# Attention scores of the first three units with K beside zeros over all 128 rows of TensorE

## What was changed

In units 0 to 2 the K of each head is copied into an array of its own, with zeros on the other head's 64 rows, and the score matmul takes all 128 rows of K and of Q. The zeros add nothing to the sums. There the triangle is added by one matmul of 128 rows in place of two of 64. K is copied by two ScalarE instructions, one for each head. In the other units K lies in the first of the two arrays and the work is as before. GpSimd writes the zeros at the start, and `zero_row`, the source of a zero fill, now lies in a buffer that is first used later.

```diff
+WIDE = 3
-        zero_row = sb("zero_row", [P, EMB])
-        kT = sb("kT", [P, SETS, SEQ])
+        kz = sb("kz", [P, SETS, 2, SEQ])
...
+        zero_row = hid[:, :, :].rearrange("p w c -> p (w c)")[:, 0:EMB]
...
+            for h in range(2):
+                nc.gpsimd.memset(kz[(1 - h) * HDIM:(2 - h) * HDIM, :, h, :], 0.0).then_inc(zeros, 1)
+                pool.wait_ge(zeros, h + 1)
...
+            def copy_qk(k, u, src):
+                s = u % SETS
+                if k == 0:
+                    nc.scalar.activation(qT[:, s, :], src, ACT.Copy).then_inc(qk_ready, 1)
+                elif u < WIDE:
+                    for h in range(2):
+                        d = slice(h * HDIM, (h + 1) * HDIM)
+                        ins = nc.scalar.activation(kz[d, s, h, :], src[d, :], ACT.Copy)
+                    ins.then_inc(qk_ready, 1)
+                else:
+                    if u < WIDE + SETS:
+                        act.wait_ge(zeros, 2)
+                    nc.scalar.activation(kz[:, s, 0, :], src, ACT.Copy).then_inc(qk_ready, 1)
...
-            def scores(h, s, i, at, lo, hi):
+            def scores(h, u, i, at, lo, hi):
+                s = u % SETS
+                if u < WIDE:
+                    return nc.tensor.matmul(ps[:, at + lo:at + hi], kz[:, s, h, P * i:P * (i + 1)], qT[:, s, P * i + lo:P * i + hi],
+                                            start=True, stop=lo > 0)
                 d = slice(h * HDIM, (h + 1) * HDIM)
-                return nc.tensor.matmul(ps[:, at + lo:at + hi], kT[d, s, P * i:P * (i + 1)], qT[d, s, P * i + lo:P * i + hi],
+                return nc.tensor.matmul(ps[:, at + lo:at + hi], kz[d, s, 0, P * i:P * (i + 1)], qT[d, s, P * i + lo:P * i + hi],
                                         start=True, stop=lo > 0)
-            def triangle(h, part, at):
+            def triangle(h, u, part, at):
+                if u < WIDE:
+                    return nc.tensor.matmul(ps[:, at:at + P], ident_bf[:, :], tri_bf[:, :], start=False, stop=True) if part == 0 else None
...
+                    pe.wait_ge(zeros, 2)
```

More of the change, by code:

```diff
@@ L226, in program @@
         consts, zero_row_set, list_zero, triangles = sem("consts"), sem("zero_row_set"), sem("list_zero"), sem("triangles")
+        zeros = sem("zeros")
         dve_step, pool_step, chain_step = sem("dve_step"), sem("pool_step"), sem("chain_step")
@@ L515, in copy_first_xnT @@
                     nc.scalar.activation(xnT[:, g * BANK:(g + 1) * BANK], ps[:, (4 + g) * BANK:(5 + g) * BANK], ACT.Copy).then_inc(xnT_ready, 1)
+            def copy_qk(k, u, src):
[11 more added lines that the diff above has]
+                    nc.scalar.activation(kz[:, s, 0, :], src, ACT.Copy).then_inc(qk_ready, 1)
             def copy_first(k):
                 act.wait_ge(proj_ready, k + 1)
-                nc.scalar.activation((qT, kT)[k][:, 0, :], ps[:, 2 * k * BANK:(2 * k + 2) * BANK], ACT.Copy).then_inc(qk_ready, 1)
+                copy_qk(k, 0, ps[:, 2 * k * BANK:(2 * k + 2) * BANK])
             act.wait_ge(consts, 1)
@@ L538, in copy @@
                     act.wait_ge(proj_ready, 2 * idx + "QK".index(kind) + 1)
-                    nc.scalar.activation((qT, kT)["QK".index(kind)][:, idx % SETS, :], place(use), ACT.Copy).then_inc(qk_ready, 1)
+                    copy_qk("QK".index(kind), idx, place(use))
                 elif kind == "N":
@@ L680, in item @@
                     pe.wait_ge(triangles, 4)
-                s = u % SETS
+                    pe.wait_ge(zeros, 2)
                 if n < 2 * BIG:
                     (h, i, _), = ITEM[n]
[L685 to L688, removed]
+                    scores(h, u, i, at, 0, BANK)
+                    triangle(h, u, 0, at)
+                    triangle(h, u, 1, at)
+                    scores(h, u, i, at, BANK, width(i)).then_inc(scores_ready, 1)
                 else:
+                    ins = None
                     for h, i, off in ITEM[n]:
-                        scores(h, s, i, at + off, 0, width(i))
+                        scores(h, u, i, at + off, 0, width(i))
                     for part in range(2):
                         for h, i, off in ITEM[n]:
-                            ins = triangle(h, part, at + off)
+                            ins = triangle(h, u, part, at + off) or ins
                     ins.then_inc(scores_ready, 1)
```

## The program it belongs to

```
xn = layernorm(x)
Q, K = xn @ WQ, xn @ WK                      # 16 heads of 64
scores = K Q^T / sqrt(64)                    # for each head and batch: 1024 x 1024
scores = triu(scores); where scores == 0: the lowest float
attn = softmax(scores)                       # only its diagonal is used below
v_down = diag(attn) * (xn @ WV_down)
s = xn + mean over heads of (v_down @ WV_up)
g = silu(top-2 of 16 experts' FFN of xn)
out = x + s * g
```

## Baseline

| | |
|---|---|
| time, median of 3 runs | 930.9 us (928.56 to 933.54) |
| profiled execution: its own time, its span | 929.77 us, 927.9 us |
| busy share of the span | TensorE 93%, VectorE 81%, ScalarE 71%, GpSimd 22% |
| granted TensorE clock, mean of the span | 0.957 |
| score matmuls (line 665) | 1536 instructions, 492.3 us busy |
| triangle matmuls (line 672) | 2 x 512 instructions, 89.2 and 89.1 us busy |

### Profiler output for the unedited kernel

The page is one execution under the profiler, slowest core; times in us unless marked ns, Lnnn a source line. Parts: engine busy times, 40 slices in busy tenths (PEclk is TensorE's granted clock), DMA queues, the critical chain, the costliest instruction groups (busy, mean ns, idle before and its releaser), DMA issues. The chain is left out here.

```text
span 927.9 us, 13573 instructions
## 1 busy us (share of the span) xinstructions
PE 862.9 (93%) x4289; PEld 462.6 (50%) x4290; DVE 748.8 (81%) x1624; ACT 662.4 (71%) x1359; POOL 201.9 (22%) x246
## 2 busy tenths in 40 slices
PE   3899699999999999999999999999999999999966
PEld 1463234444455556555555555545554444445544
DVE  7748989999887877777787778788898899888833
ACT  3558488989777677667676677888886888777722
POOL 1000088777000000000000000000035045554512
PEclk9679699999899999999999999999998999999978
DMA  9601112333223212222222211211122122211220
GB/s 324 197 1 46 47 46 71 99 98 98 77 64 88 72 69 46 69 70 91 47 69 69 91 24 47 70 46 47 47 63 75 46 81 80 80 69 36 69 69 23
DMA packets 117094, 67.72 MB, mean 73 GB/s; under 512 B 69408, under 2 KB 110368, under 8 KB 112672
## 3 DMA queue, kind: packets, MB, share of 16 engines
q1 hardware_dynamic: 112928, 58.47, 21.5%
q0 software_dynamic: 4096, 8.40, 2.9%
HBM read 16.52 MB, written 50.33 MB: 72 GB/s over the span
## 5 line engine op out<-in xcount | busy, mean ns | idle before, releaser
L665 PE MATMUL ps<-qT,kT 64*128 64x512 f32 (+3 forms) x1536 | 492.3, 543 | 22.2 <-DVE all_nmax L899 21.8
L608 ACT ACTIVATE ex<-masked,all_nmax 128x512 f32<-128x512 f32 (+7 forms) x512 | 391.3, 766 | 45.3 <-DVE all_nmax L899 41.3
L899 DVE CUSTOM_DVE_ANT_0 masked<-ps,zero_mark 128x512 f32<-128x512 f32 (+7 forms) x512 | 367.1, 751 | 12.2 <-DVE zero_mark L889 7.1
L889 DVE TENSOR_SCALAR zero_mark<-ps 128x896 bf16<-128x896 f32 (+4 forms) x224 | 213.4, 971 | 53.3 <-PE ps L665 47.2
L665 PEld LDWEIGHTS ps<-qT,kT 64*128 64x128 f32 x1536 | 171.5, 192 | 115.3 <-issue 54.8
L592 ACT ACTIVATE copied_sc<-ps 128x1024 bf16<-128x1024 f32 (+3 forms) x160 | 125.2, 784 | 103.5 <-PE ps L665 88.8
L889 DVE TENSOR_SCALAR zero_mark<-copied_sc 128x1024 bf16<-128x1024 bf16 (+3 forms) x160 | 65.3, 409 | 66.6 <-ACT copied_sc L592 66.0
L440 POOL TENSOR_TENSOR all_diag<-all_diag,all_esum 128x128 f32<-128x128 f32 (+1 forms) x5 | 2.1, 414 | 469.3 <-DMA all_diag<-exps_dram 469.3
L608 ACT ACTIVATION_READ_ACCUMULATOR ex<-masked,all_nmax 128x1 f32 x512 | 97.0, 189 | 0.0
L672 PEld LDWEIGHTS ps<-swapped_tri,swapped_ident 64*128 64x128 bf16 x512 | 39.5, 96 | 112.5 <-issue 107.6
L672 PE MATMUL ps<-tri_bf,ident_bf 64*128 64x128 bf16 x512 | 89.2, 220 | 0.0
(11 more groups left out here) (120 smaller groups left out, 633.2 us busy)
## 6 DMA issues: line engine op xcount, KB each, us to landing
exps_dram<-ex SPq DMA_DIRECT2D x32, 1024.0 KB, 3.9
routed_dram<-zero_row SPq DMA_DIRECT2D x1, 5120.0 KB, 26.3
xg<-routed_dram SPq DMA_DIRECT2D x10, 512.0 KB, 4.0
expert_out_dram<-shared SPq DMA_DIRECT2D x10, 512.0 KB, 3.2
x_sb<-x_dram SPq DMA_DIRECT2D x4, 512.0 KB, 5.2
out_dram<-x_sb SPq DMA_DIRECT2D x8, 256.0 KB, 3.1
gate_up_sb<-gate_up_dram SPq DMA_DIRECT2D x1, 1536.0 KB, 8.2
down_sb<-down_dram SPq DMA_DIRECT2D x1, 1024.0 KB, 8.9
```

The source lines that it names most:

```text
L608: ins = nc.scalar.activation(ex[:, s, h * SEQ + P * i:(h + 1) * SEQ], masked[:, n % MASKED, off:off + width(i)], ACT.Exp, bias=all_nmax[:, ...
L665: return nc.tensor.matmul(ps[:, at + lo:at + hi], kT[d, s, P * i:P * (i + 1)], qT[d, s, P * i + lo:P * i + hi], start=True, stop=lo > 0)
L889: nc.vector.tensor_scalar(cut(zero_mark[:, n % 4, :], n, w), src, 0.0, NEG, ALU.is_equal, ALU.mult).then_inc(marked, 1)
L899: ins = nc.vector.tensor_tensor_reduce(out=masked[:, n % MASKED, off:off + width(i)], in0=place(("item", k), off, width(i)), in1=zero_mark ...
```

## Measured

Run time stayed within half a per cent, down by 0.48%.

| | before | after |
|---|---|---|
| time, median of 13 runs each | 929.87 us | 924.03 us (920.08 to 930.39) |
| ratio | | 0.9952 (95% interval 0.993 to 0.9973) |
| profiled execution: its own time, its span | 929.77, 927.9 us | 926.43, 924.7 us |
| granted TensorE clock, mean of the span | 0.957 | 0.975 |

Measured a second time, the changed kernel took 922.02 us against 928.45 us, ratio 0.9929 (0.9903 to 0.9956). It is faster by about 6 us, inside the range that was given and a little over half of the 9.9 us that were forecast.

A forecast was written before the change was run, and what follows sets the result against it. Early units were taken as bound largely by TensorE at its low clock, VectorE bounding some stretches. Gains of 6, 2, 0.5 and 2 us against 1 us for the K copy gave -9.5 us: 921 us, range 913 to 931.

The forecast's parts named there:

- half-filled rows keep the clock low in unit 0: First stretch, until about 56 us: TensorE never idle yet at the lower clock; half-filled rows called the likeliest reason.
- 38 was assumed: First low stretch: the higher clock was taken to come at about 38 us instead of 56.
- The prediction's sign for it: First stretch: the clock comes back only after 128-row work has run in between; in 57 to 60 us it is 1.00.
- That it saves 6 us: First low stretch: half of 18 us is 9 us, counted as 6 because short logit matmuls may let the clock fall.
- the second triangle (-2 us): First three units: the second triangle matmul goes, 48 times; 2 us saved where TensorE sets the pace.
- the gain of 2 us in unit 1: Second low stretch, about 66 to 73 us: the change was to give 2 us.
- The 0.5 us in unit 2: Third low stretch, slice from 92.8 us: VectorE busy for nine tenths, so a gain of only 0.5 us.
- The start was counted as 1 us: Start: K copied by two instructions of 1.0 us; the first scores wait for the first copy, costing 1 us.
- a GpSimd that was called idle: Start: the zeros are written by an idle GpSimd before 24 us; no cost was counted.
- The sum: First three units: all gains and costs together, -9.5 us.
- The gain should last to the end: Behind unit 2: nothing is tied to a fixed time, so the gain should last to the end.

## Review

### Why the prediction was right in its direction and too large in its size

A unit here is the scores of two heads for one batch, an item a block of 128 rows of them. Scores are called wide where one matmul fills all 128 rows of TensorE, with zeros on the other head's rows, and narrow where it uses the 64 rows of its head.

The main cause of the outcome: while the scores of unit 0 are wide, TensorE's granted clock is low for 3.4 us there instead of 23.9 us, and the unit takes 34.5 us from its first score to the first score of the next, not 41.2 us. That is 6.7 us, in both profiles of the changed kernel. It is the wide form and nothing else of the change: with no unit wide and the rest kept, the time was 1.0015 of before (0.9988 to 1.0042). And it is unit 0: with that unit alone wide the kernel took 922.13 us, with three wide 922.02 us, before 928.45 us.

Point by point:

- **That half-filled rows keep the clock low in unit 0, and that filling them brings it back, was right.** It came back at 42 us (38 was assumed), after TensorE had run nothing but wide scores and triangles from the fall on. With both heads' scores on rows 0 to 63, one behind the other as in the wide form, TensorE was busy throughout and the clock stayed at 0.50 for 30.7 us; the kernel took 943.2 us. So at the low level it was the filling of the rows that made the difference, not how long the matmuls stream. Before, the scores of the two heads ran side by side on both halves of the rows and the clock stayed low as well, so in unit 0 two half-filled matmuls did not do what one filled one did. The Trainium skill, "TensorE: Matmul & The Clock Gate", Part 1, says that activity of the array releases the throttle; here a TensorE that the profile shows as always busy stayed at 1.2 GHz for those 30.7 us. The prediction's sign for it, that before the clock came back once 128-row work had run in between, was loose: 128-row logit matmuls also ran at 38.5 to 42.1 and 48.5 to 52.1 us, and the clock stayed at 0.50.
- **That it saves 6 us came out at 6.7 us partly by luck.** The prediction halved the time at the low clock and then took a third off, for logit matmuls that might let the clock fall again. In unit 0 they did not: it stayed at 1.00 from 41.7 to 62.1 us, logits included. By the same halving the 20.5 us less at the low clock are worth about 10 us (an estimate). Some 3.5 us of that did not come, most likely for the reason of the next point, which the prediction did not have.
- **The step that failed: a wide score was counted as costing TensorE what a narrow one does, less the second triangle (-2 us).** Before, neighbouring scores of the two heads ran side by side on the two halves of the rows: 0.97 us from one 896-column item to the next at the high clock, against 1.62 us wide. The rows for it stood in the trace of before, in the score matmul that starts 0.01 us behind a triangle of the other head's item. The Trainium skill names this in "TensorEngine Tiling (Array Packing)", Key Properties: different tiles can run their matmuls in parallel. The trace agrees, with these two numbers. With all 32 units wide the kernel took 949.88 us, though its mean clock was the highest of all runs (0.986).
- **So the gain of 2 us in unit 1 did not come.** Wide, unit 1 took 23.0 us with 3.4 us at the low clock and 21.3 us with none; narrow before, 21.8 us with 6.8 us at the low clock. The longer scores took what the clock gave, as far as these times show; VectorE, busy for 14.8 of the 16 us from 69 to 85 us in the profile without a low clock, bounds this unit as well, and no run separates the two.
- **The 0.5 us in unit 2 turned into a loss of 1.1 us** (34.9 to 36.0 us, in both profiles). It is the wide form: with unit 0 alone wide, unit 2 took 34.8 us. VectorE sets the pace there, as was said, so the higher clock gains nothing.
- **The start was counted as 1 us and cost 2.3 to 3.3 us** in the two profiles, of which 0.2 and 0.5 us are a later landing of x and not the change. The second copy of K was sized right (2.05 us for two, 1.02 for one). What was missed is the fill of zeros on a GpSimd that was called idle: a VectorE instruction of 0.17 us in the first layer norm took 1.38 and 1.68 us, and ended 0.03 us behind the fill. With half of the fill, over by 6.25 us, it took 0.17 us again. So the cost hangs on tenths of a microsecond: with all units wide and the whole fill, x landed earlier, the instruction began at 6.04 us, ahead of the second half of the fill (6.16 us), took 0.17 us, and the first score was only 0.35 us later than before. The Trainium skill, "SBUF — State Buffer", section "SBUF: two separate sides", says that VectorE in a mode with two ports and GpSimd take turns on a shared pair of ports, each for a whole instruction; the end of the wait fits that.
- **The sum.** By the first profile, the first score 3.25 us later, unit 0 -6.73, unit 1 +1.24 and unit 2 +1.13 make -1.11 us where unit 3 begins; by the second, +2.33, -6.71, -0.46 and +1.12 make -3.72 us. The forecast was -9.5.
- **"The gain should last to the end" held in the sum, but units behind unit 2 changed both ways.** The rest of the span is 805.7 us before and 803.6 and 801.6 us after; with the sum above, the two profiled executions gain about 3 and 8 us, and the gains by the medians, 5.8 and 6.4 us, lie between. Unit 3 is 2.1 us longer in both profiles after (22.5 against 20.4 us), and has a low clock for 6.8 us where before has none; with unit 0 alone wide (22.3 us) and with three units on rows 0 to 63 (22.8 us) it is longer too, with a low clock for 3.4 us, and with no unit wide it is 20.4 us again. Unit 25 is 3.4 us shorter (24.2 against 27.6 us). There the profile of before has, at 707 us, a VectorE instruction that waited for GpSimd (2.57 us) and a low clock right after it, from about 711 to 718 us; both profiles after have the wait (2.18 and 2.14 us) without the low clock, and with one unit wide there is no wait and the unit takes 22.9 us. The prediction had none of this. Whether it comes with the shifted times or by chance is open: with no unit wide unit 25 was shorter too (26.0 us) and the rest 802.2 us, at a time that was no better than before.

### What to carry to other kernels

Where TensorE is always busy and the granted clock is still low, look at how many of its rows each matmul uses: filling them, even with zeros, was worth more than it cost here (6.7 us in unit 0), but only in the stretch that was low. Where the clock is high, matmuls on different halves of the rows run side by side, and that is given up; read it from the distance between neighbours' starts, not from the busy sums, which overlap. A fill on an idle GpSimd was not free while VectorE worked (an instruction of 0.17 us took up to 1.82 us): put it where VectorE has slack, or make it short. And ask of a change near the start what it moves later: here units 3 and 25, whose work is as before, changed by 2.1 and 3.4 us.

### What the runs showed of the hardware

- The half-filled rows did not pull the clock down by themselves. With the scores of three units on rows 0 to 63 the clock, once back at 69 us, stayed at 1.00 through unit 1, and before, it is 1.00 from about 244 to 711 us with scores of 64 rows among other work. What they failed to do in unit 0 is to raise it again. On rows 0 to 63 alone they failed in unit 2 as well (0.50 from 110.0 to 137.4 us). In unit 2 before, with the two heads side by side on both halves, it did come back in a stretch of nothing but such scores, at about 104 us; why there and not in unit 0 is open. Nor does a run tell filled rows from a matmul that takes the whole array at once: in these kernels the two go together.
- A lone narrow item loses against a wide one: 1.44 us against 1.19 us for 640 columns between two pieces of 128-row work. One triangle less is 0.05 us of it; the rest fits a cost of passing from work on half of the rows to work on all of them and back, which was not measured by itself.
- The wait of VectorE for GpSimd turns up again late in the kernel, where it depends on small shifts. Before, timeline of VectorE and GpSimd (the wait is read from its end, 0.23 us behind GpSimd's; when the instruction began, GpSimd was still at an indirect DMA, 706.55 to 707.50 us):

```profile
707.09 2.57 DVE L889 TENSOR_SCALAR zero_mark<-copied_sc 128x768 bf16<-128x768 bf16 x1 [0.58 <-ACT copied_sc L592]
...
707.51 1.92 POOL L467 TENSOR_TENSOR shared<-shared,top_w 128x1024 f32<-128x1024 f32 x1
```

With one unit wide and half of the fill the same instruction took 0.36 us and was over 0.87 us before this work of GpSimd began:

```profile
705.63 0.36 DVE L917 TENSOR_SCALAR zero_mark<-copied_sc 128x768 bf16<-128x768 bf16 x1 [0.58 <-ACT copied_sc L613]
...
706.86 1.93 POOL L474 TENSOR_TENSOR shared<-shared,top_w 128x1024 f32<-128x1024 f32 x1
```
